# Expert stage of a four-block transformer kernel: a third activation buffer, another order of steps, straight code, and output products with high and low weights side by side

**Profiler page.** How to read it: one execution, slowest core, us unless ns; L and a number is a source line. 1 busy time by engine, 2 the same in 40 slices (tenths; PEclk the granted TensorE clock), 3 DMA queues, 4 the chain that set the end, 5 groups by cost and what they waited for, 6 DMA issues and landing times. The chain is left out here.

```text
span 2619.6 us, 39018 instructions
## 1 busy us (share of the span) xinstructions
PE 2114.1 (81%) x13674; PEld 1587.1 (61%) x13674; DVE 1766.3 (67%) x3031; ACT 1171.1 (45%) x2326; POOL 587.8 (22%) x674
## 2 busy tenths in 40 slices
PE   4799925554888499946499999999665999999997
PEld 2599814333555279935355555554444888888886
DVE  5577679986677668669778888886365444555443
ACT  2466426441755155325147777777563222222221
POOL 3555400000533124323413333331010000000000
PEclk9899958776999799979779999999877999999999
DMA  3000010000000200013401111110233000000001
GB/s 127 9 1 1 1 51 1 0 1 25 1 21 23 73 25 17 1 65 136 131 11 42 42 42 42 42 34 19 72 137 131 17 6 12 17 18 17 18 1 65
DMA packets 105502, 97.66 MB, mean 37 GB/s; under 512 B 8416, under 2 KB 92128, under 8 KB 104800
## 3 DMA queue, kind: packets, MB, share of 16 engines
q1 hardware_dynamic: 104320, 92.67, 11.4%
q10 hardware_dynamic: 992, 2.49, 0.3%
HBM read 57.00 MB, written 38.01 MB: 36 GB/s over the span
## 5 line engine op out<-in xcount | busy, mean ns | idle before, releaser
L2239 DVE TENSOR_REDUCE attention_negmax<-attention_psum_a 128x2 f32<-128x1024 f32 (+3 forms) x384 | 355.2, 953 | 72.4 <-PE attention_psum_a L2145 41.9
L2275 ACT ACTIVATE attention_weights<-attention_psum_b 128x512 f32<-128x512 f32 (+3 forms) x768 | 322.8, 498 | 125.2 <-PE attention_psum_b L2171 122.3
L2744 ACT ACTIVATE moe_hf<-moe_psum_hidden 128x512 f32<-128x512 f32 x176 | 104.6, 600 | 315.7 <-PE moe_psum_hidden L114 304.8
L2171 PE MATMUL attention_psum_b<-attention_qT,attention_kT 64*128 64x512 f32 (+3 forms) x768 | 209.1, 411 | 6.0 <-ACT attention_weights L2275 3.0
L2139 PE MATMUL attention_psum_a<-attention_kT,attention_qT 64*128 64x512 f32 (+3 forms) x768 | 177.8, 407 | 11.0 <-DVE attention_negmax L2239 6.9
L2171 PEld LDWEIGHTS attention_psum_b<-attention_qT,attention_kT 64*128 64x128 f32 x768 | 103.2, 186 | 117.1 <-ACT attention_weights L2275 91.9
L2084 POOL TENSOR_SCALAR_AFFINE_SELECT attention_weights<-attention_weights 128x512 f32<-128x512 f32 x128 | 81.5, 637 | 382.0 <-ACT attention_weights L2275 382.0
L2185 PE MATMUL attention_psum_pv<-attention_weights,attention_v_in 128*32 128x512 f32 (+3 forms) x1536 | 162.8, 503 | 1.0 <-POOL attention_weights L2084 0.9
L2781 DVE CAST moe_A_high<-moe_hf 128x512 fp32r<-128x512 f32 x128 | 54.6, 426 | 130.6 <-ACT moe_hf L2744 130.4
L2139 PEld LDWEIGHTS attention_psum_a<-attention_kT,attention_qT 64*128 64x128 f32 x768 | 91.1, 191 | 57.9 <-DVE attention_negmax L2239 17.6
L2763 DVE SCALAR_TENSOR_TENSOR X<-moe_psum_out,WT,X 128x192 f32 x128 | 53.4, 417 | 83.5 <-PE moe_psum_out L114 83.5
(11 more groups left out here) (450 smaller groups left out, 6696.5 us busy)
## 6 DMA issues: line engine op xcount, KB each, us to landing
qkv<-qkv_out SPq DMA_DIRECT2D x32, 512.0 KB, 2.9
attention_qk_in<-qkv SPq DMA_DIRECT2D x16, 512.0 KB, 4.0
attention_v_in<-qkv SPq DMA_DIRECT2D x16, 512.0 KB, 4.1
xf_turned<-after_xs SPq DMA_DIRECT2D x32, 256.0 KB, 2.0
moe_xs<-xf_turned SPq DMA_DIRECT2D x8, 1024.0 KB, 6.3
X<-in_x SPq DMA_DIRECT2D x4, 1024.0 KB, 12.2
residual<-cross_l_out SPq DMA_DIRECT2D x32, 128.0 KB, 1.7
mlp_r<-residual SPq DMA_DIRECT2D x32, 128.0 KB, 2.0
```

The lines of the kernel that those rows point to most:

```text
L2171: pe.matmul(bank[:, 0:cols.stop - cols.start], kT[q, k, h // 2, j * P:(j + 1) * P], qT[q, k, h // 2, cols], start=True, stop=True).then_in ...
L2239: v.tensor_reduce(nm[:, f, i, 2 * p:2 * p + 2], ring_a[x % 2][:, :, 0:n_cols], AX.X, ALU.max, negate=True)\
L2275: act.activation(pt[:, x % PT, h, lo:HALF], ring_b[(k + y) % 3][:, 0:HALF - lo], ACT.Exp).then_inc(b_read.sem, 1)
L2744: act.activation(hf[:, j % 2], hid[u % RING][:], ACT.Gelu).then_inc(act_read.sem, 1)
```

**Old kernel.**

| | before |
|---|---|
| median of 3 runs | 2629.16 us (2622.38 to 2632.42) |
| profiled execution | 2621.28 us, span 2619.6 us |
| mean granted TensorE clock over the span | 0.913 of full speed |
| PE (matmul) busy | 2114.1 us, 81% |
| PEld (weight load) busy | 1587.1 us, 61% |
| DVE busy | 1766.3 us, 67% |
| ACT busy | 1171.1 us, 45% |
| expert stage: first matmul starts | 1993.70 us |
| expert stage: last matmul starts | 2603.27 us |
| TensorE clock in 2150 to 2220 / 2290 to 2360 / 2430 to 2500 us | 1.00 / 0.98 / 0.98 |
| VectorE busy in 2220 to 2290 us | 36.29 us of 70.00 |

**Computes.**

```python
HID = MID = 512
xf = _rms(x, n2_w).reshape(-1, C)                       # 4096 tokens x 256
o0 = _gelu(xf @ e0_up.T) @ e0_down.T
o1 = jax.nn.silu(xf @ e1_w1.T) * (xf @ e1_w2.T) @ e1_down.T
o2 = _gelu(_gelu(_gelu(xf @ e2_l1.T) @ e2_l2.T) @ e2_l3.T) @ e2_l4.T
o3 = _gelu(_gelu(xf @ e3_down.T) @ e3_up.T) @ e3_out.T
moe = wts[:, 0:1] * o0 + wts[:, 1:2] * o1 + wts[:, 2:3] * o2 + wts[:, 3:4] * o3
moe = moe.reshape(B, T, C).at[:, :, :M].set(0.0)        # M = 64
return x + moe
```

**Modification.**

- The high and low parts of the three-dimensional weights with 192 output columns (`e0_down`, `e1_down`, `e2_l4`, `e3_out`) lie side by side in one tensor. An output chunk is now one matmul of 384 columns (high activations on both parts) and one of 192 columns (low activations on the high part), in place of three of 192. The high x low product gathers in the second half of the PSUM tile, and VectorE adds the two halves to X in two instructions, the second waiting for the first.
- A third buffer C, and another order of steps, in which each step is at least one step away from the one whose result it reads.
- The loop over groups is written out for all 8 groups on all engines.
- The weight stage writes the low and high parts into the new, strided places.

```diff
--- before.py
+++ after.py
@@ -1366,6 +1366,13 @@
             names = " ".join("abcd"[:len(ap.shape) - 1])
             return ap.rearrange(f"p {names} -> p ({names})")
 
+        def part(ap, at, n):
+            return ap[:] if n == ap.shape[1] * ap.shape[2] else flat(ap[:])[:, at:at + n]
+
+        def loaded_part(ap, j, n):
+            whole = raw[:, j % RING, 0:n]
+            return whole.rearrange("p (c n) -> p c n", c=ap.shape[1]) if n == ap.shape[1] * ap.shape[2] else whole
+
         with nc.Block() as block:
             @block.sync
             def _(sp):
@@ -1378,14 +1385,13 @@
             def _(act):
                 for j, (_, hi, _, at, n) in enumerate(jobs):
                     act.wait_ge(loaded[j % RING], 16 * (j // RING + 1))
-                    act.copy(flat(hi[:])[:, at:at + n], raw[:, j % RING, 0:n]).then_inc(high, 1)
+                    act.copy(part(hi, at, n), loaded_part(hi, j, n)).then_inc(high, 1)
 
             @block.vector
             def _(v):
                 for j, (_, hi, lo, at, n) in enumerate(jobs):
                     v.wait_ge(high, j + 1)
-                    v.tensor_tensor(flat(lo[:])[:, at:at + n], raw[:, j % RING, 0:n], flat(hi[:])[:, at:at + n].bitcast(F32),
-                                    ALU.subtract).then_inc(low, 1)
+                    v.tensor_tensor(part(lo, at, n), loaded_part(hi, j, n), part(hi, at, n).bitcast(F32), ALU.subtract).then_inc(low, 1)
                 v.wait_ge(low, len(jobs))
 
 
@@ -2611,7 +2617,12 @@
 
     W = {}
     for w, rows, cols in EXPERT_SHAPES:
-        W[w] = [mem.enter_context(nc.sbuf_tensor(f"{w}_{part}", [P, rows // P, cols], F32R)) for part in ("high", "low")]
+        if cols == OUTC:
+
+            W["wide_" + w] = mem.enter_context(nc.sbuf_tensor(w + "_parts", [P, rows // P, 2, cols], F32R))
+            W[w] = [W["wide_" + w][:, :, part] for part in range(2)]
+        else:
+            W[w] = [mem.enter_context(nc.sbuf_tensor(f"{w}_{part}", [P, rows // P, cols], F32R)) for part in ("high", "low")]
     return W
 
 
@@ -2619,10 +2630,11 @@
 
 
 
-    STEPS = (("hidden", "e0_up", "x", "A", "gelu"), ("hidden", "e3_down", "x", "B", "gelu"), ("out", "e0_down", "A", 0),
-             ("hidden", "e3_up", "B", "A", "gelu"), ("gated", "e1_w1", "x", "B", "silu"), ("out", "e3_out", "A", 3),
-             ("hidden", "e2_l1", "x", "A", "gelu"), ("out", "e1_down", "B", 1), ("hidden", "e2_l2", "A", "B", "gelu"),
-             ("hidden", "e2_l3", "B", "A", "gelu"), ("out", "e2_l4", "A", 2))
+
+    STEPS = (("hidden", "e0_up", "x", "A", "gelu"), ("hidden", "e3_down", "x", "B", "gelu"), ("hidden", "e2_l1", "x", "C", "gelu"),
+             ("out", "e0_down", "A", 0), ("hidden", "e3_up", "B", "A", "gelu"), ("hidden", "e2_l2", "C", "B", "gelu"),
+             ("out", "e3_out", "A", 3), ("gated", "e1_w1", "x", "A", "silu"), ("hidden", "e2_l3", "B", "C", "gelu"),
+             ("out", "e1_down", "A", 1), ("out", "e2_l4", "C", 2))
 
     blocks, starts = [], {}
     for s, step in enumerate(STEPS):
@@ -2646,14 +2658,15 @@
         xs = sb("xs", [P, 2, 2, KC, GC], F32R)
         A = [sb("A_high", [P, 4, GC], F32R), sb("A_low", [P, 4, GC], F32R)]
         B = [sb("B_high", [P, 4, GC], F32R), sb("B_low", [P, 4, GC], F32R)]
+        C = [sb("C_high", [P, 4, GC], F32R), sb("C_low", [P, 4, GC], F32R)]
         silu, hf = sb("silu", [P, 2, GC]), sb("hf", [P, 2, GC])
         hid = [ps(f"hidden{i}", [P, GC]) for i in range(RING)]
-        po = [ps(f"out{i}", [P, OUTC]) for i in range(4)]
+        po = [ps(f"out{i}", [P, 2 * OUTC]) for i in range(4)]
         xs_in = [sem(f"xs_loaded{k}") for k in range(2)]
-        names = ("made", "act_read", "gate_read", "high_ready", "low_ready", "out_made", "out_read")
-        made, act_read, gate_read, high_ready, low_ready, out_made, out_read = (Signal(sem(w)) for w in names)
+        names = ("made", "act_read", "gate_read", "high_ready", "low_ready", "out_made", "out_half", "out_read")
+        made, act_read, gate_read, high_ready, low_ready, out_made, out_half, out_read = (Signal(sem(w)) for w in names)
         flat = lambda ap: ap.rearrange("p o d -> p (o d)")
-        buffers = {"A": A, "B": B}
+        buffers = {"A": A, "B": B, "C": C}
         src = D["XT"].rearrange("(g i) p s t -> g i p s t", i=GT)
 
         with nc.Block() as block:
@@ -2665,7 +2678,8 @@
                     sp.dma_start(xs[:, k].bitcast(F32).rearrange("p s c (i t) -> p (s c) i t", i=GT),
                                  src[bass.ds(g, 1)].rearrange("o i p s t -> p s (o i) t")).then_inc(xs_in[k], 16)
 
-                slots(sp, [(0, load)], GROUPS)
+                for g in range(GROUPS):
+                    load(g, g % 2)
 
             @block.tensor
             def _(pe):
@@ -2698,14 +2712,19 @@
                         u_at = starts[s]
                         src = source(step[2], s)
                         if step[0] == "out":
-                            wh, wl = W[step[1]]
+                            wide = W["wide_" + step[1]]
                             for i in range(GT):
                                 t = slice(i * P, (i + 1) * P)
                                 out_read.room(pe, OUTS * g + o, 4)
                                 for c, (h, l, ready) in enumerate(src):
                                     if i == 0 and ready is not None:
                                         low_ready.done(pe, len(stores) * g + ready)
-                                    m = mm3(pe, po[o % 4][:], h[:, t], l[:, t], wh[:, c], wl[:, c], c == 0, c == len(src) - 1)
+                                    last = c == len(src) - 1
+                                    if last:
+                                        pe.matmul(po[o % 4][:, 0:OUTC], l[:, t], wide[:, c, 0], start=False, stop=False)
+                                    m = pe.matmul(po[o % 4][:], h[:, t], wide[:, c].rearrange("p s n -> p (s n)"), start=c == 0, stop=last)
+                                    if not last:
+                                        pe.matmul(po[o % 4][:, 0:OUTC], l[:, t], wide[:, c, 0], start=False, stop=False)
                                 m.then_inc(out_made.sem, 1)
                                 o += 1
                         else:
@@ -2722,7 +2741,8 @@
                                 m.then_inc(made.sem, 1)
                                 u += 1
 
-                slots(pe, [(0, group)], GROUPS)
+                for g in range(GROUPS):
+                    group(g, g % 2)
 
             @block.scalar
             def _(act):
@@ -2744,11 +2764,12 @@
                             act.activation(hf[:, j % 2], hid[u % RING][:], ACT.Gelu).then_inc(act_read.sem, 1)
                             j += 1
 
-                slots(act, [(0, group)], GROUPS)
+                for g in range(GROUPS):
+                    group(g, g % 2)
 
             @block.vector
             def _(v):
-                for s in (gate_read, high_ready, low_ready, out_read):
+                for s in (gate_read, high_ready, low_ready, out_half, out_read):
                     s.open(v)
 
                 def group(g, k):
@@ -2760,8 +2781,10 @@
                                 out_made.done(v, OUTS * g + o + 1)
                                 x = flat(G["X"][:, bass.ds(n, 1), FROZEN:])
                                 out_read.room(v, OUTS * g + o, GT)
-                                v.scalar_tensor_tensor(x, po[o % 4][:], flat(WT[:, bass.ds(n, 1), step[3]:step[3] + 1]), x,
-                                                       ALU.mult, ALU.add).then_inc(out_read.sem, 1)
+                                share = flat(WT[:, bass.ds(n, 1), step[3]:step[3] + 1])
+                                v.scalar_tensor_tensor(x, po[o % 4][:, OUTC:], share, x, ALU.mult, ALU.add).then_inc(out_half.sem, 1)
+                                out_half.done(v, OUTS * g + o + 1)
+                                v.scalar_tensor_tensor(x, po[o % 4][:, 0:OUTC], share, x, ALU.mult, ALU.add).then_inc(out_read.sem, 1)
                                 o += 1
                             continue
                         while u < starts[s + 1]:
@@ -2784,7 +2807,8 @@
                                 j += 1
                             u += 1
 
-                slots(v, [(0, group)], GROUPS)
+                for g in range(GROUPS):
+                    group(g, g % 2)
                 out_read.done(v, OUTS * GROUPS)
 
 
```

**Estimate beforehand.** TensorE was taken to bound the expert stage, about 610 us of matmuls. Terms of 25, 9.5 and about 9 us summed to 43 to 44 us less, giving 2585 us, range 2571 to 2599 us.

**Outcome.** Run time went down by 1.6%.

| | before | after |
|---|---|---|
| median | 2625.77 us (4 runs, 2615.24 to 2632.42) | 2582.88 us (4 runs, 2581.24 to 2584.47) |
| ratio, 95% interval | | 0.9839 (0.982 to 0.9858): 1.6% faster |
| profiled span | 2619.6 us | 2578.5 us |
| expert stage, start of first to start of last matmul | 1993.70 to 2603.27 = 609.57 us | 1999.37 to 2561.71 = 562.34 us |
| mean granted clock over the span | 0.913 | 0.909 |

What follows compares the result with a forecast made beforehand.

Steps and rivals of the forecast that it cites:

- e2_l4: Output step of each expert group, said to wait 0.97 us for the last low part, about 1.2 us with its first matmul.
- The price of a wide chunk: Output products of the expert stage: a chunk goes from 0.334 to 0.284 us, over 512 chunks 25 us less.
- The wait for the last low part: Step e2_l4 of the expert stage: about 1.2 us lost, removed from 8 groups by the new order, 9.5 us.
- e2_l3: Hidden step of each expert group, directly ahead of e2_l4 in the old order; the prediction gave it no wait and no size.
- The loop edges: Group loop of the expert stage: three edges, about 1.9 us each, two with a fallen clock; about 9 us gained.
- VectorE's second add: Output tiles: 128 more VectorE instructions of 0.417 us stay off the path but for 0.4 us at the end.
- The clock: Rival in the expert stage: denser stream granted 0.913, not 1.00, kernel about 2640 us; slower was given 0.02.

**Why the prediction was right, and where its parts differ.**

The kernel went from 2625.77 to 2582.88 us; 2585 was forecast, 43 to 44 us below the first median of 2629.16 us. TensorE bounds the expert stage, and the cause of the gain is that its stream got shorter and lost its gaps: the stage fell from 609.57 to 562.34 us. The largest part is the wide output matmul, 25.7 us: with three matmuls of 192 columns alone put back, the stage took 588.06 us and the kernel 2608.44 us.

- **The price of a wide chunk (right).** A chunk, one matmul of 384 columns and one of 192 in place of three of 192, was to cost 0.284 us instead of 0.334, 25 us in all. An output step of 16 chunks took 4.57 us instead of 5.34, 0.286 us a chunk; 32 x 16 x 0.048 is 24.6 us, and the hidden steps behind output steps, 5.45 instead of 5.48 us, give part of the rest to 25.7. It works because 192 columns already stand on a floor: with the low product cut to 96 columns the step stayed at 4.55 us. So two narrow matmuls that share a stationary operand pay the floor twice, and one wide one pays once for its columns. The Trainium skill, TensorE: Matmul & The Clock Gate, section LDWEIGHTS (loading the stationary operand), gives a weight load as its columns over 1.2 GHz, for 128 columns 107 ns by an estimate from it. The 0.111 us between starts in the narrow stream is near that; that the load sets this floor no run shows.
- **The wait for the last low part (right, a little small).** The forecast had 1.2 us at `e2_l4` in 8 groups, 9.5 us. With the old order alone put back the stage took 573.78 us, 11.4 us more. There `e2_l4` lost 1.30 us in each group. The rest is at `e2_l3`, which the forecast left out though it too reads what the step before it had just written: it lost 0.12 to 0.17 us there, and in the kernel before it took 11.1 us where 48 matmuls of 512 columns need 10.88. It shows as a step that is a little long, with no large idle time on any one row.
- **The loop edges (the sum right, the cause incomplete).** Three edges were taken at 9 us, to be gained by writing out the loop. In the kernel before they took 9.8 us: 6.2 us between the last matmul of a pass and the first of the next, and 3.6 us in the steps behind, which ran in part at the half clock at two of the edges. With narrow products and the new order the stage took 598.64 us in the loop and 588.06 in straight code, 10.6 us less; the medians, 2615.87 and 2608.44 us, differ by 7.4. But with wide products the loop of two groups cost nothing, 562.39 against 562.34 us. So either part alone removes the edges, and the forecast gave them to one. What costs time at an edge is the jump of TensorE to instructions that it has to fetch again. In the kernel before the queue that loads TensorE's instructions moved 8 or 9 packets in each pass, and each branch took 3.4 to 3.8 us. In the wide form a pass has 256 fewer TensorE instructions, about 1540 in place of 1790; that queue moved six packets in the first pass and none later, and each branch took 0.2 us. With wide products in a loop of four groups, about 3070 instructions a pass, it fetched in both passes, the branch took 3.5 us and 1.15 us of idle stood at the edge. The Trainium skill, Runtime: NRT & Kernel Launch, section Instruction fetch mechanics, gives TensorE room for 2048 instructions, refilled in blocks of 256, and says that a taken branch whose target lies outside the current window of two pages must wait for a fetch. The traces agree with the block size (about 260 recorded instructions a packet) and with the wait. They differ on the window: a jump back over some 1540 instructions, six packets, did not wait. Nor was a body under 2048 instructions enough: with some 1790 the jump waited. Where between the two the limit lies, no run shows.
- **VectorE's second add (right).** It has 128 more instructions of 0.42 us, and TensorE waited for none of them: its only wait in the stage's stretch is that for the first load. VectorE is busy for 128 of 200 us there. At the end, where 0.4 us was forecast, the program is 0.5 us longer behind the last matmul.
- **The clock (rival, did not come).** A denser stream that is granted less, 0.913 instead of 1.00, was to give 2640 us. The stage ran at 1.00 from 2010 to 2560 us, 100% busy.

Against these parts stand 5.7 us by which the stage began later in the profiled execution, from a lower clock at the end of the attention stage (0.64 in 1840 to 1865 us against 0.89). The kernel before shows the same spread between its own runs, 2617.44 us at a mean clock of 0.915 and 2633.91 at 0.907. So it is not put down to the change; whether the change shifts how often it happens stays open.

That the medians fell by 42.9 us, so close to the 43 to 44 us of the forecast, is in part luck. The stage gained 47.2 us, each of the three terms having been a little small (25 us against 25.7, 9.5 against 11.4, 9 against 9.8), and against the median of 13 more runs of the kernel before, 2629.37 us, the change gains 46.5 us. The first four runs had a median of 2625.77 us, two of them lying at 2615.24 and 2622.38 us.

The parts of the stage, one after the other: new order in the loop with narrow products 609.57 to 598.64 (10.9 us), straight code 598.64 to 588.06 (10.6 us), wide products 588.06 to 562.34 (25.7 us). The middle value holds some of the clock: in that execution the first hidden step ran 1.2 us quicker, and all three edges were followed by the half clock instead of two. Without the first step and the edges the three narrow stages take 591.4, 579.7 and 579.7 us, so the order is worth 11.7 us.

**What to carry to other kernels.**

Where two narrow matmuls share the stationary operand, put their moving operands side by side: the distance between starts of a narrow stream shows the floor, and the slope between two wider shapes gives the price of the wide one. Put a step between one that writes a buffer and one that reads it, and compare the length of each step with its count times the plain distance, since small waits hide there. Before writing out a loop, look how long its branch takes and whether its body is fetched again on every pass; making the body shorter can be worth the same.

**What the runs showed of the hardware.**

- A TensorE loop with about 1540 recorded instructions a pass was fetched once (six packets of 16,384 bytes); its branch took 0.2 us and TensorE did not stand idle. With about 1790 instructions a pass 8 or 9 packets were fetched in every pass, the branch took 3.4 to 3.9 us and TensorE stood idle for 1.67 to 2.17 us; with about 3070 it was 13 packets, 3.5 us and 1.15 us.
- An idle time of about 2 us ahead of the first matmul of a pass was followed by the half clock (1.2 GHz) in five of six edges of narrow kernels, 1.7 us more each; behind the idle times of 0.97, 1.05 and 1.15 us the next matmuls kept the full clock (2.4 GHz).
- Cutting a 192-column fp32r matmul to 96 columns in a stream with ones of 384 changed an output step of 16 chunks by 0.01 to 0.02 us.
